# Graph attention: weighted rows summed by one float32 product, logits spread from three bfloat16 pieces

**Trace summary.** One profiled execution on the slowest core, in us unless ns is written; L12 is line 12 of the kernel. 1 busy time (PEld: TensorE's weight loads), 2 busy tenths in 40 slices (PEclk: granted clock), 3 DMA queues, 4 the chain that ended last, 5 costly groups with the idle time before them and its releaser, 6 DMA issues. The chain is left out here.

```text
span 4122.5 us, 60612 instructions
## 1 busy us (share of the span) xinstructions
PE 2269.3 (55%) x14374; PEld 1707.7 (41%) x14375; DVE 2019.9 (49%) x7707; ACT 1100.9 (27%) x3817; POOL 1833.4 (44%) x1851
## 2 busy tenths in 40 slices
PE   2322221254544433313891269999999999531992
PEld 0100000133333221201451148888888888431661
DVE  9200028433323313212004359998988898873543
ACT  0000000000000000000220138887877777410110
POOL 2777770366666545667005414444434443004004
PEclk9755555566666555656896679999999999755996
DMA  5200000233333502010221132222222223332123
GB/s 165 79 7 8 7 8 0 85 90 89 91 93 88 88 14 71 19 48 20 93 66 44 54 98 69 69 70 65 70 63 64 64 68 60 106 112 71 59 64 106
DMA packets 287542, 268.51 MB, mean 65 GB/s; under 512 B 162861, under 2 KB 243371, under 8 KB 286917
## 3 DMA queue, kind: packets, MB, share of 16 engines
q0 software_dynamic: 74848, 146.87, 14.0%
q1 hardware_dynamic: 207718, 114.49, 9.9%
q10 hardware_dynamic: 4736, 4.29, 0.3%
HBM read 197.19 MB, written 68.30 MB: 64 GB/s over the span
## 5 line engine op out<-in xcount | busy, mean ns | idle before, releaser
L1426 POOL DMA_INDIRECT l_rows<-xl_tab,l_ra x440 | 450.7, 1024 | 636.7 <-DMA l_ra<-rec_a 429.9
L663 POOL DMA_INDIRECT c_rows<-h_tab,c_idx x440 | 418.7, 952 | 370.4 <-ACT c_idx L675 197.9
L685 PE MATMUL c_ps<-c_rows,c_hot 128*128 128x256 f32 x880 | 328.4, 534 | 413.7 <-DVE c_hot L705 198.5
L380 POOL DMA_INDIRECT rec_c<-p_stage_r,p_stage_i x390 | 414.8, 1064 | 200.8 <-issue 121.7
L820 POOL DMA_INDIRECT rec_a<-m_stage_r,m_stage_i x390 | 386.9, 992 | 146.5 <-issue 113.1
L685 PEld LDWEIGHTS c_ps<-c_rows,c_hot 128*128 128x128 f32 x880 | 221.7, 267 | 520.0 <-issue 290.0
L1570 DVE CUSTOM_DVE_ANT_0 l_junk<-l_ps_lb,l_pen 128x256 bf16<-128x256 f32 x880 | 319.5, 419 | 60.0 <-DMA xd_buf<-p_zeros 30.6
L713 DVE TENSOR_TENSOR x_sb<-x_sb,c_ps 128x256 f32 x220 | 91.7, 417 | 395.9 <-remote 248.3
L1489 PE MATMUL l_bank_l<-g_att_d,l_rz 128*128 128x4 f32 x1760 | 241.5, 257 | 42.6 <-ACT l_rz L1476 28.9
L1489 PEld LDWEIGHTS l_bank_l<-g_att_d,l_rz 128*128 128x128 f32 x1760 | 224.3, 194 | 54.1 <-ACT l_rz L1476 37.2
L1532 PE MATMUL l_ps_lb<-ident,l_ls 128*128 128x128 f32 x1760 | 241.3, 283 | 7.8 <-issue 5.8
(11 more groups left out here) (437 smaller groups left out, 5637.0 us busy)
## 6 DMA issues: line engine op xcount, KB each, us to landing
m_w<-in_L_ffn_w SPq DMA_DIRECT2D x16, 1024.0 KB
rec_a<-p_blank SPq DMA_DIRECT2D x110, 102.0 KB
l_ra<-rec_a SPq DMA_DIRECT2D x220, 51.0 KB
e_w<-in_L_ffn_W SPq DMA_DIRECT2D x16, 512.0 KB, 9.8
xd_buf<-p_zeros SPq DMA_DIRECT2D x7, 1024.0 KB
e_xin<-xd_buf SPq DMA_DIRECT2D x56, 128.0 KB, 2.1
ye_buf<-e_yout SPq DMA_DIRECT2D x56, 128.0 KB, 1.7
c_rows<-h_tab,c_idx POOLq DMA_INDIRECT x440
```

Source lines behind the costliest of these rows:

```text
L380: pool.indirect_dma_start(K["rec_c"], bass.IndirectOffsetOnAxis(ap=stage_i[:, u, k:k + 1], axis=0), stage_r[:, u, k, :], None).then_inc(s_ ...
L663: pool.indirect_dma_start(rows[:, u, j, :], None, K["h_tab"], bass.IndirectOffsetOnAxis(ap=idx[:, u, j:j + 1], axis=0)).then_inc(s_rows[u] ...
L685: mm = pe.matmul(ps[u % NB][:, :], hot[:, u, j, :], rows[:, u, j, :], start=(j == 0), stop=(j == SUB - 1))
L1426: pool.indirect_dma_start(rows[:, u, j, :], None, K["xl_tab"], bass.IndirectOffsetOnAxis(ap=ra[:, u, j, A_SRC:A_SRC + 1].bitcast(I32), axi ...
```

**Old kernel.**

| what | before |
|---|---|
| time, median of three runs | 4111.88 us |
| the profiled execution: time, span | 4124.26 us, 4122.5 us |
| TensorE (PE) busy over the span | 2269.3 us (55%) |
| VectorE (DVE) busy | 2019.9 us (49%) |
| ScalarE (ACT) busy | 1100.9 us (27%) |
| GpSimd (POOL) busy | 1833.4 us (44%) |
| attention: first `hot` to the last sum of `ps_ag` | 2428.1 us to 3552.1 us |

**Task.**

```python
e = x_l[src] + x_r[dst] + (ea @ W_e).reshape(-1, H, C)
e = jnp.where(e > 0, e, NEG_SLOPE * e)
logits = jnp.einsum('ehc,hc->eh', e, att)
m = jax.ops.segment_max(logits, dst, num_segments=N)
a = jnp.exp(logits - m[dst])
denom = jax.ops.segment_sum(a, dst, num_segments=N)
alpha = a / denom[dst]
out = jax.ops.segment_sum(x_l[src] * alpha[..., None], dst, num_segments=N)
```

**Change tried.** The one-hot matrix `hot` is written in float32, tile by tile, and the sum over edges is one float32 product for each tile instead of three bfloat16 ones; the split into `rest` and `low` goes, and so does a clamp of the exponent. The logits are split on VectorE into three bfloat16 pieces of 4 heads (`part`, 12 columns), two small transposes turn them over (`ps_part`), ScalarE copies them out (`part_t`), and one product with a 12-row selection matrix (`pick`) spreads each head. That puts one more step of age between a logit and its use: the oldest work in step s is now group s-6.

```diff
-        hot = t("hot", [P, U, SUB, P], BF16)
+        hot = t("hot", [P, U, SUB, P], F32)
...
-        LAST = 5
+        LAST = 6
...
+                if live(s, 3, SUPERS):
+                    r = s - 3
+                    act.wait_ge(S["pt"], r + 1)
+                    wait(act, S["lb"], r - 1)
+                    act.activation(part_t[:, r % 2, :], ps_part, ACT.Copy).then_inc(S["ptc"], 1)
...
-                    pe.wait_ge(S["low"], SUB * r + SUB)
+                    pe.wait_ge(S["val"], r + 1)
+                    pe.wait_ge(S["val1"], r + 1)
                     wait(pe, S["acc"], r - 1)
                     for j in range(SUB):
-                        one = hot[:, v, j, :]
-                        parts = (low[:, v % 2, j, :], uppers(rest[:, v % 2, j, :]),
-                                 uppers(val[:, v % 2, j, :, :].rearrange("p h c -> p (h c)")))
-                        for n, part in enumerate(parts):
-                            pe.matmul(ag[:, 0:AGW], one, part, start=(j == 0 and n == 0),
-                                      stop=(j == SUB - 1 and n == 2))
+                        pe.matmul(ag[:, 0:AGW], hot[:, v, j, :], val[:, v % 2, j, :, :].rearrange("p h c -> p (h c)"),
+                                  start=(j == 0), stop=(j == SUB - 1))
...
-                    pe.wait_ge(S["ls"], r + 1)
-                    wait(pe, S["tm"], 4 * r)
-                    for h in range(HEADS):
-                        for j in range(SUB):
-                            mm = pe.transpose(ps_lb[:, h, j * P:(j + 1) * P],
-                                              ls[:, v, j, h:h + 1].to_broadcast([P, P]), ident[:, :])
-                    mm.then_inc(S["lb"], 1)
+                    r = s - 2
+                    pe.wait_ge(S["p2"], r + 1)
+                    wait(pe, S["hot_c"], 2 * min(s, SUPERS))
+                    wait(pe, S["stk_c"], min(s, SUPERS))
+                    wait(pe, S["ptc"], r)
+                    for j in range(SUB):
+                        mm = pe.transpose(ps_part[:, j * P:(j + 1) * P],
+                                          part[:, r % 2, j, :, :].rearrange("p k h -> p (k h)"), K["ident_b"][:, :])
+                    mm.then_inc(S["pt"], 1)
...
+                    r = s - 3
+                    pe.wait_ge(S["ptc"], r + 1)
+                    wait(pe, S["tm"], 4 * r)
+                    for h in range(HEADS):
+                        mm = pe.matmul(ps_lb[:, h, :], pick[:, h, :], part_t[:, r % 2, :], start=True, stop=True)
+                    mm.then_inc(S["lb"], 1)
...
+            dve.wait_ge(S["pb"], 3)
+            dve.tensor_scalar(row_i[:, :], row_i[:, :], HEADS - 1, None, ALU.bitwise_and).then_inc(S["pick0"], 1)
+            dve.wait_ge(S["pick0"], 1)
+            dve.tensor_copy(row_h[:, :], row_i[:, :]).then_inc(S["pick0"], 1)
+            dve.wait_ge(S["pick0"], 2)
+            dve.tensor_scalar(pick[:, :, :], head_f[:, :, :], row_h[:, :], None, ALU.is_equal).then_inc(S["pick"], 1)
...
-                    dve.wait_ge(S["sub"], r4 + 1)
-                    dve.tensor_scalar(arg[:, v4, :, :], arg[:, v4, :, :], 0.0, None, ALU.min).then_inc(S["arg"], 1)
                 if live(s, 0, SUPERS):
                     dve.wait_ge(s_ra[u], 16 * i + 16)
-                    dve.tensor_tensor(hot[:, u, :, :],
-                                      K["iota_f"][:, :].rearrange("p (o n) -> p o n", o=1).to_broadcast([P, SUB, P]),
-                                      ra[:, u, :, A_LOC:A_LOC + 1].to_broadcast([P, SUB, P]), ALU.is_equal
-                                      ).then_inc(S["hot"], 1)
-                if on3:
-                    dve.wait_ge(S["tm"], 4 * r3 + 4)
-                    wait(dve, S["mst"], r3)
-                    dve.tensor_tensor(mnew[:, v3, :], tmax[:, v3, :], m, ALU.max).then_inc(S["mn"], 1)
+                    for j in range(SUB):
+                        ins = dve.tensor_scalar(hot[:, u, j, :], K["iota_f"][:, :], ra[:, u, j, A_LOC:A_LOC + 1], None,
+                                                ALU.is_equal)
+                    ins.then_inc(S["hot"], 1)
+                if on2:
+                    dve.wait_ge(S["ls"], r + 1)
+                    wait(dve, S["pt"], r - 1)
+                    dve.tensor_copy(part[:, r % 2, :, 0, :], ls[:, v, :, :]).then_inc(S["p0"], 1)
...
+                    dve.wait_ge(S["p0"], r + 1)
+                    dve.tensor_tensor(left[:, r % 2, :, :], ls[:, v, :, :], part[:, r % 2, :, 0, :], ALU.subtract
+                                      ).then_inc(S["p0l"], 1)
...
+                    dve.wait_ge(S["p0l"], r + 1)
+                    dve.tensor_copy(part[:, r % 2, :, 1, :], left[:, r % 2, :, :]).then_inc(S["p1"], 1)
...
+                    dve.wait_ge(S["p1"], r + 1)
+                    dve.tensor_tensor(part[:, r % 2, :, 2, :], left[:, r % 2, :, :], part[:, r % 2, :, 1, :],
+                                      ALU.subtract).then_inc(S["p2"], 1)
...
-                    whole = [val[:, v4 % 2, j, :, :].rearrange("p h c -> p (h c)") for j in range(SUB)]
-                    some = [rest[:, v4 % 2, j, :] for j in range(SUB)]
-                    dve.wait_ge(S["val"], r4 + 1)
-                    for j in range(SUB):
-                        if j == SUB - 1:
-                            dve.wait_ge(S["val1"], r4 + 1)
-                        dve.tensor_tensor(some[j], whole[j], uppers(whole[j]), ALU.subtract).then_inc(S["rest"], 1)
...
-                    for j in range(SUB):
-                        dve.wait_ge(S["rest"], SUB * r4 + j + 1)
-                        dve.tensor_tensor(low[:, v4 % 2, j, :], some[j], uppers(some[j]), ALU.subtract
-                                          ).then_inc(S["low"], 1)
```

More of the change, by code:

```diff
@@ L1362, in attend @@
         val = t("val", [P, 2, SUB, HEADS, HC + 1], F32)
-        rest = t("rest", [P, 2, SUB, AGW], F32)
-        low = t("low", [P, 2, SUB, AGW], BF16)
+        part = t("part", [P, 2, SUB, 3, HEADS], BF16)
+        left = t("left", [P, 2, SUB, HEADS], F32)
+        part_t = t("part_t", [3 * HEADS, 2, SUPER], BF16)
+        pick, head_f = (t(n, [3 * HEADS, HEADS, P], d) for n, d in (("pick", BF16), ("head_f", F32)))
+        row_i, row_h = t("row_i", [3 * HEADS, 1], I32), t("row_h", [3 * HEADS, 1], F32)
         pen_b = t("pen_b", [P, 1], F32)
@@ L1369, in attend @@
         ps_stk = bank_t[0:STK, P:2 * P].bitcast(BF16)
+        ps_part = bank_t[0:3 * HEADS, 2 * P:3 * P].bitcast(BF16)
         bank_l = c.enter_context(nc.psum_tensor("l_bank_l", [P, 512], F32))
@@ L1377, in attend @@
         s_rows = K["dma_sems"]("l_rows", U)
-        names = ("hot stk_ps hot_c stk_c z rz lg ls lb tm mn mr ml dm mst c md sub arg a val1 val rest low ag sc acc pb"
+        names = ("hot stk_ps hot_c stk_c z rz lg ls p0 p0l p1 p2 pt ptc lb tm mn mr ml dm mst c md arg a val1 val ag sc acc pb pick0 pick"
                  ).split()
         S = {n: sem("l_" + n) for n in names}
-        LAST = 5
+        LAST = 6
         WORDS = 40
@@ L1418, in _ @@
             pool.memset(pen_b[:, :], -FAR).then_inc(S["pb"], 1)
+            pool.iota(head_f[:, :, :], pattern=[[1, HEADS], [0, P]], base=0, channel_multiplier=0,
+                      allow_small_or_imprecise_dtypes=True).then_inc(S["pb"], 1)
+            pool.iota(row_i[:, :], pattern=[[0, 1]], base=0, channel_multiplier=1).then_inc(S["pb"], 1)
             def gather(s, u, i, _):
@@ L1433, in _ @@
             act.preload_act_table(ACT.Exp)
-            act.wait_ge(S["pb"], 1)
+            act.wait_ge(S["pb"], 3)
             def step(s, u, i, ctx):
@@ L1439, in step @@
                     act.wait_ge(S["stk_ps"], r + 1)
-                    wait(act, S["md"], r - 3)
-                    wait(act, S["tm"], 4 * (r - 4))
+                    wait(act, S["md"], r - U + 1)
+                    wait(act, S["tm"], 4 * (r - U + 1))
                     act.activation(hot_b[:, v, :], ps_hot, ACT.Copy).then_inc(S["hot_c"], 1)
@@ L1445, in step @@
                                    ).then_inc(S["hot_c"], 1)
-                if live(s, 5, SUPERS):
-                    r, v = s - 5, (u - 5) % U
-                    accb = A["acc"][:, bass.ds(ctx[s - 5], 1), :].rearrange("p o c -> p (o c)")
+                if live(s, 3, SUPERS):
[3 more added lines that the diff above has]
+                    act.activation(part_t[:, r % 2, :], ps_part, ACT.Copy).then_inc(S["ptc"], 1)
+                if live(s, 6, SUPERS):
+                    r, v = s - 6, (u - 6) % U
+                    accb = A["acc"][:, bass.ds(ctx[r], 1), :].rearrange("p o c -> p (o c)")
                     act.wait_ge(S["c"], r + 1)
@@ L1455, in step @@
                     ins.then_inc(S["sc"], 1)
-                if live(s, 4, SUPERS):
-                    r, v = s - 4, (u - 4) % U
+                if live(s, 5, SUPERS):
+                    r, v = s - 5, (u - 5) % U
                     act.wait_ge(S["arg"], r + 1)
@@ L1466, in step @@
                     ins.then_inc(S["val1"], 1)
```

(102 more changed lines are left out.)

11 lines of the change are left out of this document (removed).

**Predicted.** ScalarE, about 4.1 us a step, was to bound the attention beside a new loop of 4.0 to 4.2 us. Gaining 0.2 to 0.4 us over 220 steps, 45 to 90 us, less some 6 us, gave 4048 us (3985 to 4108).

**Outcome.** The edit cost 1.7% of the run time.

The change made the kernel slower. After it, the median of ten runs is 4193.16 us (4156.71 to 4222.53), beside 4115.95 us for the kernel before (4097.41 to 4138.34); the ratio is 1.0169, with a 95% interval of 1.0133 to 1.0204. I had forecast 4048 us.

What follows compares the result with a forecast made beforehand.

Steps and rivals of the forecast that it cites:

- VectorE's relief: In the attention, VectorE loses four passes (1.36 us a step) and the clamp, gains about 0.5 us, leaving about 3.5 us.
- the size of the float32 product: In TensorE's sum over edges, two float32 products of about 0.22 us replace six bfloat16 ones of 0.11 us, gaining 0.25 us.
- the spread of the logits: On TensorE, four bfloat16 products and two short transposes, 0.55 us, replace eight float32 transposes, 0.87 us.
- ScalarE at 4.1 us: In the attention, ScalarE gains one copy of some 0.27 us a step, comes to about 4.1 us and becomes the limit.
- the new loop: In each attention step, maximum, split logits, turn, spread, next maximum: 4.0 to 4.2 us, beside ScalarE as the limit.
- the interruptions of about half a microsecond a step: In the attention, hiccups of one engine or another, near half a microsecond a step, were expected to remain.
- The way to a slower end: Spread waits for late last piece; hops and hiccups land on the loop: step 5.15 us, kernel about 4155 us; slower 0.10.

**Why the prediction was wrong.**

In what follows a step is the time from one maximum to the next, one group of 256 edges on, 220 of them in the attention; an undisturbed step is the commonest length at full clock. The main cause of the slowdown is the four products in each step, new with the change, that spread the logits and contract over only 12 rows. With the same kernel and those products padded to 128 rows by zeros, all instruction counts on TensorE and all columns being the same, the time went from 4193.16 to 4112.28 us, level with the 4115.95 us before. The 12 rows cost in two ways: in a stretch of 860 us of the attention TensorE ran at half clock for about 14% of the time (granted clock 0.93) and not 4% (0.98), and the going over to 12 rows and back took 0.2 us in each undisturbed step (4.65 against 4.44 us). The half clock is the larger part: with the steps of both kernels parted, those with half clock and those right behind them make about 71 us of the difference, and all the others about 21 us. The attention became 86 us shorter. That the 12 rows bring half clock in this kernel is shown; whether it is by the few rows themselves or by the gaps of 0.1 us around the four products is not.

Point by point:

- VectorE's relief was forecast as a fall from 4.42 to about 3.5 us a step. It came: 3.6 us. But it brought nothing here, because VectorE then waited about 1 us in each undisturbed step for TensorE.
- The first step of the prediction that failed is the size of the float32 product, a term of TensorE's work in a step, which was 4.28 us before and was to fall to about 3.7 us. I took a row of four float32 matrix instructions of 264 columns, 0.22 us each, for four products. It was two products of two instructions each. A float32 product of 260 columns takes 0.48 us from start to start, and the two in a step 0.96 us, where six bfloat16 products took 0.68 us: a loss of 0.28 us, not a gain of 0.25 us. The page "FP8 and Floating Point Precision" of the Trainium skill, under TensorE Precision Notes, has true float32 as four passes through the array; this trace agrees, with 0.48 us beside 0.11 us for a bfloat16 product of the same width.
- The second is the spread of the logits, forecast as 0.55 us against 0.87 us for the float32 transposes. With the gap ahead of it and the small transposes it took 0.85 us (0.21 for the transposes, 0.54 for the spread, 0.10 of new gap), and another 0.09 us went ahead of the small transposes, so it lost 0.07 us instead of gaining 0.32 us. Of its 0.94 us, 0.2 us came from the 12 rows. The Trainium skill, in "TensorE: Matmul & The Clock Gate" under Why this matters for your kernels, lets a product over 32 rows take the time of one over 128. The trace agrees for 12 rows: one product lasted 0.268 us, and over 128 rows 0.273 us. What cost was the change of rows: 0.10 us more ahead of the four, and 0.54 us instead of 0.44 us from the first of them to the product behind.
- Together these put TensorE's step at 4.65 us, not 3.7 us. So TensorE became the limit, not ScalarE at 4.1 us as forecast, and not the new loop. The loop was added up to 4.0 to 4.2 us; with TensorE's sum cut to one bfloat16 pass, the undisturbed step was 4.36 us with TensorE waiting for the split logits, so the loop is real and a little longer than I made it, but TensorE's own work took longer still.
- The third is the sentence that the interruptions of about half a microsecond a step would remain as they were. It left out the clock. Before, 8% of the stretch of 860 us was at half clock, and a step with half clock in it was 1.12 us longer than the steps away from it (5.93 against 4.81 us). After, it was 14%, with TensorE as the limit, and such a step was 2.07 us longer (6.88 against 4.81 us), the one right behind it 0.37 us. That is 0.31 of the 0.32 us by which the mean step grew. The steps away from the half clock did not grow on average, though the undisturbed one grew by 0.23 us: the other interruptions added 0.39 us a step before (4.81 against 4.42 us) and 0.16 us after (4.81 against 4.65 us), which I put down to VectorE's new room, without a run that shows it.
- The way to a slower end that I named, the spread waiting for the last piece of the logits, was not the main one: TensorE waited for that piece 22 us of 860, and 18 us of these lay in the two steps behind a half-clock one, so the wait mostly followed the half clock. The two figures given for that way do not follow from each other, either: 220 steps of 5.15 us are 1133 us, 9 us more than the attention took before, while 4155 us is 43 us more than the whole kernel took before.

Taken alone, the float32 sum made the kernel faster, 4093.63 us (ratio 0.9949): the undisturbed step was 4.56 us, longer than the 4.42 us before, but the steps at full clock took 4.79 us on average beside 4.80 us, and the clock was 0.99. Why the clock rose there, no run shows. The split logits alone made it slower by 2.8%, and padded to 128 rows beside the float32 sum they ended level with the kernel before (4112.28 us), behind the float32 sum alone. What raises or lowers the clock in each form is not settled in full: with the sum cut to one bfloat16 pass, padding to 128 rows moved the clock only from 0.67 to 0.71.

**What to carry to other kernels.**

Count how many matrix instructions one product makes before its row is used as a price: float32 products are two here, and the pair costs over four times the bfloat16 one (0.48 against 0.11 us). When TensorE is to become the limit, its granted clock is a term of the sum: take the share at half clock from the view by stretches, and ask which new products fill fewer rows. A product with few rows is not cheaper than one with all rows (0.268 against 0.273 us), and the change of rows costs on top; where the rest of the operand can be zeros, padding to 128 rows is worth a run, as it gave back 81 us here for one clearing of a tile and a taller selection matrix, both ahead of the loop.

**What the hardware showed that was not expected.**

- Padding by zeros was enough: 116 rows of zeros in the moving operand of four products of a step, with ones and zeros in the same rows of the stationary one, moved TensorE's granted clock from 0.93 to 0.98.
- Going over from products of 128 rows to 12 rows, and back, cost about 0.1 us each way (0.21 against 0.11 us to the first, 0.54 against 0.44 us for four), though one product lasted as long with 12 rows as with 128. The two small transposes, with 128 rows and 12 columns, look alike: 0.09 us more ahead of them, and 0.21 us to the next start where two with 128 columns took 0.12 us. No run parted what that costs.
- Less work for TensorE made the kernel slower: the sum in one bfloat16 pass, 0.72 us less for TensorE in a step, took 4358.70 us against 4193.16 us, at a clock of 0.67. With the 12-row products in the step, the clock was 0.93 with the float32 sum (0.96 us), 0.88 with six bfloat16 products (0.68 us) and 0.67 with the one pass (0.24 us); whether the work itself or the waits that come with less of it decide this was not parted.
- Stretches at half clock also began with hardly a pause of TensorE ahead of them. Around 2721 us, after the change, the sum's four instructions took 1.78 us instead of 1.12 us although TensorE had paused for only 0.17 us in that step, and had been busy for 20.47 of the 20.80 us before (the second fence, from the view by stretches, clock 1.00):

```profile
2719.53 0.61 PE L1503 MATMUL l_bank_l<-g_att_d,l_rz 128*128 128x4 f32 x4 [0.17 <-ACT l_rz L1488]
...
2720.49 1.78 PE L1513 MATMUL l_ps_ag<-l_val,l_hot 128*128 128x260 f32 x4
```

```profile
2700.00:2720.80 20.80, 20.47 (x196) 16.33 (x195) 15.91 (x102) 17.78 (x67) 8.56 (x9) 1.00 0.27 68
```

The Trainium skill, in "TensorE: Matmul & The Clock Gate" under Why this matters for your kernels, ties the fall of the clock to pauses between bursts of products. In these rows it fell with no pause longer than 0.17 us in the 20 us before, so a long pause is not the only way.
